# Query stage of a transformer kernel: normalised rows split in bf16 and transposed by DMA, in place of TensorE turns

## The chip, the cores and the metric

The kernel runs on one core of a Trainium2 chip. The metric is the device time of one execution in microseconds (us). The kernel before takes 1279.76 us, the median of three runs (1277.89 to 1282.87).

## The reference

`x` has two batches of 512 rows of 1024 numbers. Four residual steps follow one another, each on layer-normalised rows:

```python
x = x + tanh(g_xattn[0]) * quantised_matmul(layernorm(x), ctx)
x = x + tanh(g_ffn[0])   * (layernorm(x) @ W_org.T + mixed_lora(layernorm(x)))
x = x + tanh(g_xattn[1]) * cross_attention(layernorm(x), ctx)      # 32 heads, 8 key/value heads
x = x + tanh(g_ffn[1])   * two_of_three_experts(layernorm(x))
```

The change lies between the second step and the queries of the third, `layernorm(x) @ Wq`.

## The kernel before, in words

All products in fp32 accuracy are made of three bf16 products: an operand is split in a high part (its bf16 rounding) and a low part (what is left, in bf16), and `triple` (L621) multiplies high by high, high by low and low by high. A row tile is 128 rows of `x`; there are eight of them (`TT` = 8, four for each batch, `TB` = 4). `X` holds the rows in fp32 in their natural layout, a row to a partition. A product contracts over partitions, so the normalised rows have to stand transposed: `XTh` and `XTl` hold the high and low parts with the 1024 columns cut into eight chunks of 128 that lie on the partitions, and the 1024 rows along the free axis of each chunk.

The stage of the second step goes tile by tile. TensorE (PE) runs `token_tile` (L797): 8 chunks of `W_org` and 4 of the low-rank path, 6 matmuls of 512 columns each, 72 in all, into a pair of PSUM banks that alternates with the tile. VectorE (DVE) adds the product to `X` (L1600), takes the mean and variance of the new rows (L1377 to L1384), gets the root from ScalarE (ACT, L1098), refines it (L1390 to L1396) and writes the normalised rows in fp32 to `xn[0]` or `xn[1]` (L1404). Then PE turns them: `turn_behind` (L695) makes eight fp32 transposes of 128x128 into banks 4 and 5 (L700); ACT writes the high part from the banks to `XTh` (L1194) and DVE the low part to `XTl` (L1518). The turn of a tile is placed in PE's order behind the products of the next tile, so that DVE has time for the rows; the loop that sets this order is `token_phase`, one on PE (L818) and one on DVE (L1592). ACT's part is `normalise_all` (L1197).

```python
with pe.Fori(0, TT // 2 - 1) as i:
    token_tile(2 * i + (m0 + 1), 2 * i + 1, 1, w_h, w_l, lora)
    turn_behind(2 * i + m0, 0)
```

Each engine takes its instructions in the written order and waits on semaphores. `turned` counts PE's turns, `t_hi` and `t_lo` the written high and low halves, `nat_mm` the finished products of a tile, `x_up` the updated halves of `X`.

Behind the last product PE goes on with the query items: item n makes 128 columns of the queries of one batch (48 matmuls; items 0 to 7 are batch 0). Items 0 and 1 (`Q_EARLY` = 2) stand between the last two turns, in `first_queries` (L847). From item 4 on (`Q_S`, L965; it is also the first that waits for the second four tiles) the matmuls of the attention's score maxima (`score_step`, L861, recorded at L867) are put between those of the items. ACT and DVE write an item's two parts (L1299, L1659), SyncE's queue (SP) sends them to `q_scr` in DRAM (L409) and brings them back in the layout of a head group (L422). SP also loads the weights of the output projection between them (L349), and GpSimd (POOL) splits these (L501, L503) before its sums of the attention's first group (L591).

Of the kernel before, what the change touches and what calls it, by code (L numbers as in the profile page):

```python
# [14 lines left out]
BF16 = mybir.dt.bfloat16  # L15
I32 = mybir.dt.int32
ALU = mybir.AluOpType
# [99 lines left out]
def build(nc, x, ctx_nat, ctx_t, wts, lora_q, lora_keys, scalars, gate_w, w1, b1, w2, b2, out):  # L117
    with ExitStack() as ctx:
# [3 lines left out]
        def sem(name):  # L122
            return ctx.enter_context(nc.semaphore(name))
# [79 lines left out]
        PS = [R[4][:, :].bitcast(F32)[:, i * REP * S:(i + 1) * REP * S] for i in range(2)] + [stage_pair[:, :]]  # L203
        o_raw = [stage_c[0][:, i * S:(i + 1) * S] for i in range(2)]
        p_sum = p_total[:, :]
        rec, onat = xn[1][:, 0:S], xn[1][:, S:]
        w1_h, w1_l, w2_h, w2_l = R[0], R[1], R[2], R[3]
        hid = R[5][:, :].bitcast(F32)
# [50 lines left out]
        x_pre = sem("x_pre")  # L259
        nat_mm = sem("nat_mm")  # L260
        x_up = sem("x_up")
        turned = sem("turned")
        t_hi = sem("t_hi")
        t_lo = sem("t_lo")
# [78 lines left out]
        def _(sp):  # L343
# [131 lines left out]
            for s in range(SLOTS):  # L475
                load_expert(W1_N(s) + KT, w2, e, 0, RING_E)
                if s == 0:
                    sp.wait_ge(turned, 3 * TT - 1)
                else:
                    sp.wait_ge(eo_done, 2 * TB * s)  # L480
                sp.dma_start(b2b[:, :], b2[bass.ds(e, 1), :].to_broadcast([P, D])).then_inc(b2_in, 16)
                load_expert(W1_N(s) + KT, w2, e, RING_E, KT)
                if s + 1 < SLOTS:
                    e = expert(s + 1)
                    load_expert(W1_N(s + 1), w1, e, 0, KT)
# [132 lines left out]
        def _(pe):  # L618
# [76 lines left out]
            def turn_behind(n, par):  # L695

                pe.wait_ge(xn_done, TT + n + 1)
                pe.wait_ge(t_lo, 2 * n)
                for k in range(KT):
                    mm = pe.transpose(bank[4 + k // 4][:, (k % 4) * P:(k % 4 + 1) * P], xn[par][:, k * P:(k + 1) * P],  # L700
                                      identf[:, :])
                mm.then_inc(turned, 1)
# [112 lines left out]
                                    False, j == JT - 1)  # L815
                mm.then_inc(nat_mm, 1)

            def token_phase(m0, w_h, w_l, lora, before_rest=lambda: None, before_last=lambda: None):  # L818
                token_tile(m0, 0, 0, w_h, w_l, lora)
                before_rest()  # L820
                with pe.Fori(0, TT // 2 - 1) as i:
                    token_tile(2 * i + (m0 + 1), 2 * i + 1, 1, w_h, w_l, lora)
                    turn_behind(2 * i + m0, 0)
                    token_tile(2 * i + (m0 + 2), 2 * i + 2, 0, w_h, w_l, lora)
                    turn_behind(2 * i + (m0 + 1), 1)
                token_tile(m0 + TT - 1, TT - 1, 1, w_h, w_l, lora)
                turn_behind(m0 + TT - 2, 0)
                before_last()
                turn_behind(m0 + TT - 1, 1)

            def query_item(item, steps=()):

# [13 lines left out]

            def first_queries():  # L847
                pe.wait_ge(wt_done, WT_AT["o"])
                pe.wait_ge(t_lo, 2 * (TT + TB))
                for item in range(Q_EARLY):  # L850
                    query_item(item)

            pe.wait_ge(cv_done, 4)
            pe.wait_ge(h_lo, JT + 1)
            pe.wait_ge(wt_done, WT_AT["q"])
            token_phase(TT, org_h, org_l, True, before_last=first_queries)


            pe.wait_ge(x_up, 4 * TT)
# [103 lines left out]

            for item in range(Q_EARLY, B * KT):
                if item == Q_S:  # L965
                    pe.wait_ge(t_lo, 4 * TT)
                if item == Q_TURN:
                    max_rows(0)
                query_item(item, scores_in(item))
# [7 lines left out]
                turn_behind(2 * TT + t, t % 2)  # L977

            def gate_logits(b):
                pe.wait_ge(t_lo, 2 * (2 * TT + TB * (b + 1)))  # L980
                pe.wait_ge(rt_read, b)
                for t in range(b * TB, (b + 1) * TB):
                    for k in range(KT):
                        cols = slice(k * D + t * P, k * D + (t + 1) * P)
                        e3 = slice(k * EXPERTS, (k + 1) * EXPERTS)
                        mm = triple([bank[6][:, t * EXPERTS:(t + 1) * EXPERTS]], XTh[:, cols], XTl[:, cols],
                                    [gwh[:, e3]], [gwl[:, e3]], k == 0, k == KT - 1)
                mm.then_inc(lg_mm, 1)
                pe.wait_ge(am_done, 4 * (b + 1))
                pe.matmul(bank[7][:, b * 2 * TB:(b + 1) * 2 * TB], onesf[:, :],  # L990
                          AM[:, b, :, :].rearrange("p a t -> p (a t)"), start=True, stop=True).then_inc(as_mm, 1)
# [39 lines left out]
            def second_layer(s):  # L1031
                for i in range(TB):
                    if not isinstance(s, int) or s > 0 or i >= 2:
                        pe.wait_ge(x_fin, 2 * TB * s + (2 * i - 2))
                    elif i == 0:
                        pe.wait_ge(t_lo, 6 * TT)
                    else:
                        pe.wait_ge(rt_read, B)
                    outs = [bank[4 + 2 * (i % 2)][:, :], bank[5 + 2 * (i % 2)][:, :]]
                    for halves in ((0,), (1,)) if i == TB - 1 else ((0, 1),):  # L1040
                        for f in range(KT):
                            if i == 0:
                                pe.wait_ge(e_lo, KT * s + (f + 1))
                                pe.wait_ge(wt_done, W1_N(s) + (KT + f + 1))
                            cols = slice(f * S + i * P, f * S + (i + 1) * P)
                            mm = triple([outs[h] for h in halves], HT_h[:, cols], HT_l[:, cols],
                                        [w2_h[:, f * D + h * HALF:f * D + (h + 1) * HALF] for h in halves],
                                        [w2_l[:, f * D + h * HALF:f * D + (h + 1) * HALF] for h in halves],
                                        f == 0, f == KT - 1)
                        mm.then_inc(b_half if halves == (0,) else b_mm, 1)  # L1050
# [26 lines left out]
        def _(act):  # L1077
# [105 lines left out]
            def normalise(n, t, par, sums, before_turn=lambda: None, rooted=False):  # L1183
# [5 lines left out]
                    act.wait_ge(abs_done, t + 1)  # L1189
                    act.activation(junk, xn[par][:, :], ACT.Abs, accum_out=rowabs[:, t:t + 1]).then_inc(abs_done, 1)  # L1190
                before_turn()
                act.wait_ge(turned, n + 1)
                for i in range(2):
                    act.activation(xt_tile(XTh, t, i), bank[4 + i][:, :].rearrange("p (k n) -> p k n", k=4),  # L1194
                                   ACT.Copy).then_inc(t_hi, 1)

            def normalise_all(n0, sums):  # L1197
                with act.Fori(0, TT // 2) as i:
                    for j in range(2):
                        normalise(2 * i + (n0 + j), 2 * i + j, j, sums)  # L1200

            def scale_rows(t):

# [42 lines left out]
            lora_exp(1)  # L1246
            for u in range(JT, B * JT):
                hidden_out(u)
            normalise_all(TT, False)

            def row_out(g):
                act.wait_ge(nm_turned, g + 1)
# [101 lines left out]
        def _(dve):  # L1354
# [55 lines left out]
                dve.wait_ge(clip, n + 1)  # L1410
                dve.tensor_scalar(dst, buf, MAGIC, MAGIC + MID, ALU.add, ALU.subtract).then_inc(done, 1)

            def normalise(n, xt, par, free):
                statistics(n, xt, par)
                apply(n, xt, par, free)

            def x_tile(t):
                return lambda h: X[:, t * D:(t + 1) * D] if h is None else X[:, t * D + h * HALF:t * D + (h + 1) * HALF]

# [94 lines left out]
            def lo_parts(n, t):  # L1514

                for i in range(2):
                    dve.wait_ge(t_hi, 2 * n + (i + 1))
                    dve.tensor_tensor(xt_tile(XTl, t, i), bank[4 + i][:, :].rearrange("p (k n) -> p k n", k=4),  # L1518
                                      xt_tile(XTh, t, i), ALU.subtract).then_inc(t_lo, 1)

# [68 lines left out]
            for u in range(JT, B * JT):  # L1589
                hidden_lo(u)  # L1590

            def token_phase(m0, gain, sums):  # L1592

                with dve.Fori(0, TT // 2) as i:
                    for j in range(2):
                        t, m = 2 * i + j, 2 * i + (m0 + j)
                        dve.wait_ge(nat_mm, m + 1)
                        for h in range(2):
                            xh = X[:, bass.ds(t * D + h * HALF, HALF)]
                            dve.scalar_tensor_tensor(out=xh, in0=bank[2 * j + h][:, :], scalar=gain, in1=xh,  # L1600
                                                     op0=ALU.mult, op1=ALU.add).then_inc(x_up, 1)
                        dve.wait_ge(x_up, 2 * (m + 1))

                        def free(m=m, t=t):
                            dve.wait_ge(turned, m - 1)
                            if sums:
                                dve.wait_ge(abs_done, t + 1)

                        normalise(m + TT, lambda h, t=t: X[:, bass.ds(t * D, D)] if h is None
                                  else X[:, bass.ds(t * D + h * HALF, HALF)], j, free)  # L1610
                        lo_parts(m, t)

            token_phase(TT, tg[:, 2:3], False)

            def invert(g, quarter):
                cols = slice(quarter * S // 4, (quarter + 1) * S // 4)
# [56 lines left out]
            def output_norm(t, after_statistics):  # L1673
# [10 lines left out]

                def free():
                    if t >= 2:
                        dve.wait_ge(turned, m - 1)
                        dve.wait_ge(abs_done, t)
                    elif t == 1:
                        dve.wait_ge(o_lo, GROUPS)  # L1690
                    else:
                        dve.wait_ge(st_mm, STEPS * GROUPS)
# [200 lines left out]
```

## Time and profile before

| what | before |
|---|---|
| median of three runs | 1279.76 us |
| the profiled execution | 1279.76 us |
| its span on the core | 1277.9 us |
| mean granted TensorE clock | 0.992 of full speed |

The span is the time from the first to the last instruction of the profiled execution; the remaining 1.9 us lie around it. The rows further down give times from the span's start.

### The profile page before, as it was taken

Reading aid. Unit: us, or ns where it says so; the run is one execution under the profiler, and the core shown is the slowest. Engines: PE = TensorE matmul, PEld = TensorE weight load, DVE = VectorE, ACT = ScalarE, POOL = GpSimd, SP = SyncE. Lnnn points to the kernel's source line nnn. Section 1 sums busy time; section 2 is a strip of 40 time slices with the busy share of each in tenths; the row PEclk is TensorE's granted clock in tenths of the full one; section 3 lists DMA queues with packets and bytes.
Section 4 is the critical chain, followed back from the end, with each engine's and each line's share of the span. In section 5 each row is a group of like instructions: output and inputs, shape, how many; then the busy total and the mean of one; then the engine's idle time right before and its main releaser. Section 6 shows DMA issues by size and latency. Waiting matters only on the chain.

```text
span 1277.9 us, 17619 instructions
## 1 busy us (share of the span) xinstructions
PE 1241.7 (97%) x6696; PEld 532.0 (42%) x6696; DVE 817.8 (64%) x1433; ACT 487.6 (38%) x853; POOL 680.5 (53%) x300
## 2 busy tenths in 40 slices
PE   8997889999999999999999999999999999999998
PEld 6564444444444422222222222234554444444444
DVE  7877931233356678899989998626556855737632
ACT  3569321011111167777777777753163010010000
POOL 6004994800014378888889888981072653534510
PEclk9998989999999999999999999999999999999999
DMA  9464232300033235454545453431163342533301
GB/s 352 143 198 148 78 122 64 100 0 0 11 107 104 77 75 118 90 114 107 114 90 114 104 118 86 99 79 21 54 195 98 103 158 87 179 100 99 115 9 57
DMA packets 44523, 130.69 MB, mean 102 GB/s; under 512 B 6816, under 2 KB 17056, under 8 KB 40352
## 3 DMA queue, kind: packets, MB, share of 16 engines
q1 hardware_dynamic: 37392, 91.93, 22.3%
q0 software_dynamic: 4608, 33.56, 13.0%
q10 hardware_dynamic: 2448, 4.20, 0.9%
q8 instruction: 47, 0.77, 0.2%
q14 instruction: 28, 0.23, 0.1%
HBM read 85.49 MB, written 10.49 MB: 75 GB/s over the span
## 4 chain that ended last, share of the span: by engine, by line
PE 75%; DVE 12%; issue 2%; ACT 1%; DMA 1%; POOL 1%; SPq 0%; POOLq 0%; DVEq 0%; ACTq 0%
PE bank L625 45%; PE bank L880 9%; DVE mxp L1631 7%; PE bank L912 7%; PE bank L867 6%; PE bank L949 5%; DVE xn L1621 2%; PE bank L700 1%; PE bank L712 1%; DVE XTl L1518 1%; DVE X L1528 0%; POOL R L591 0%; DMA stage_pair<-wts_in 0%; DVE stats L1377 0%; ACT XTh L1127 0%
## 5 line engine op out<-in xcount | busy, mean ns | idle before, releaser
L1631 DVE TENSOR_REDUCE mxp<-bank 128x1 f32<-128x512 f32 x512 | 320.5, 680 | 60.8 <-PE bank L867 60.5
L1280 ACT ACTIVATE R<-bank 128x512 f32<-128x512 f32 x512 | 273.9, 601 | 116.1 <-PE bank L949 112.9
L625 PE MATMUL bank<-XTh,R 128*128 128x512 bf16 x896 | 278.5, 380 | 0.0
L591 POOL TENSOR_TENSOR R<-R 128x2048 f32<-128x2048 f32 x48 | 218.7, 4556 | 35.4 <-ACT R L1280 28.2
L625 PE MATMUL bank<-R 128*128 128x512 bf16 x960 | 209.2, 379 | 0.0
L625 PE MATMUL bank<-XTl,R 128*128 128x512 bf16 x448 | 170.4, 380 | 0.0
L613 POOL TENSOR_TENSOR R<-stage_pair,R 128x1024 bf16<-128x1024 f32 x32 | 75.0, 2359 | 144.9 <-DVE R L1780 86.5
L625 PEld LDWEIGHTS bank<-R 128*128 128x128 bf16 (+1 forms) x960 | 94.0, 98 | 113.2
L867 PE MATMUL bank<-R 96*128 96x512 bf16 x352 | 134.6, 383 | 4.9 <-DVE mxp L1631 3.0
L880 PE MATMUL bank<-R,stage_c 128*32 128x512 f32 x1024 | 137.2, 608 | 0.5 <-ACT R L1280 0.5
L949 PE MATMUL bank<-R 98*128 98x512 bf16 x352 | 134.2, 381 | 1.9 <-ACT R L1280 1.9
L625 PEld LDWEIGHTS bank<-XTh,R 128*128 128x128 bf16 x896 | 87.9, 98 | 105.7 <-issue 1.7
L501 POOL TENSOR_TENSOR R<-stage_pair,zero 128x1024 f32 (+1 forms) x35 | 67.5, 1930 | 92.3 <-DMA stage_pair<-wts_in 76.1
L613 POOL TENSOR_TENSOR R<-stage_c,R 128x1024 bf16<-128x1024 f32 x32 | 73.6, 2312 | 53.6 <-DVE R L1780 50.2
L1338 ACT ACTIVATE R<-bank,b1t 128x512 f32<-128x512 f32 x32 | 21.9, 687 | 206.5 <-PE bank L625 206.5
L1518 DVE TENSOR_TENSOR XTl<-bank,XTh 128x512 bf16<-128x512 f32 (+1 forms) x48 | 30.7, 681 | 82.2 <-ACT XTh L1194 80.0
L867 PEld LDWEIGHTS bank<-R 96*128 96x128 bf16 x352 | 34.1, 97 | 112.9 <-DVE mxp L1631 85.5
L503 POOL TENSOR_TENSOR R<-stage_pair,R 128x1024 f32 (+1 forms) x35 | 75.1, 2146 | 5.3 <-POOL R L501 4.7
L1621 DVE RECIPROCAL xn<-p_total 128x128 f32<-128x128 f32 x64 | 59.3, 938 | 27.9 <-POOL xn L573 27.9
L591 POOL TENSOR_TENSOR stage_pair<-R 128x2048 f32<-128x2048 f32 x16 | 73.6, 4602 | 4.2 <-ACT R L1280 3.1
L912 PE MATMUL bank<-R,XTh 128*128 128x512 bf16 x256 | 69.7, 379 | 0.0
L1832 DVE SCALAR_TENSOR_TENSOR X<-xn,TV,X 128x512 f32<-128x512 f32 x32 | 67.4, 2147 | 0.1
(194 smaller groups left out, 1530.0 us busy)
## 6 DMA issues: line engine op xcount, KB each, us to landing
stage_pair<-wts_in SPq DMA_DIRECT2D x35, 512.0 KB, 3.6
R<-R POOLq DMA_DIRECT2D x16, 1024.0 KB, 6.9
stage_pair<-R POOLq DMA_DIRECT2D x16, 1024.0 KB, 7.1
stage_pair<-w_in SPq DMA_DIRECT2D x32, 512.0 KB, 3.5
stage_c<-w_in SPq DMA_DIRECT2D x32, 512.0 KB, 3.6
R<-q_scr SPq DMA_DIRECT2D x48, 128.0 KB, 2.4
XTh<-ctx_t_in SPq DMA_DIRECT2D x11, 512.0 KB, 8.0
XTh<-ctx_nat_in SPq DMA_DIRECT2D x9, 512.0 KB, 4.5
```

Of the source, the lines that this page charges most:

```text
L501: pool.tensor_tensor(hi, stage_w[stage][:, :], zero[:, :].to_broadcast([P, D]), ALU.add).then_inc(wt_hi, 1)
L503: pool.tensor_tensor(lo, stage_w[stage][:, :], hi, ALU.subtract).then_inc(wt_done, 1)
L591: pool.tensor_tensor(PS[(0, 1, 2, 1)[j]], PB[2 * j % 4], PB[2 * j % 4 + 1], ALU.add).then_inc(p_add, 1)
L613: pool.tensor_tensor(lo[:, cols], stage_e[(n - N_WT) % RING_E][:, :], hi[:, cols], ALU.subtract).then_inc(wt_done, 1)
L625: mm = pe.matmul(o, a, m, start=first and a is ah and bs is bh, stop=last and a is al)
L867: pe.matmul(bank[s_bank(u)][:, :], QS[g % 3][0:96, h * S + qt * P:h * S + (qt + 1) * P], KS[g % 3][0:96, kh * HALF:(kh + 1) * HALF], start ...
L880: mm = pe.matmul(out_bank[h * HD:(h + 1) * HD, :], weights, probs[:, h * S:(h + 1) * S], start=first, stop=last)
L912: mm = pe.matmul(outs[h], a[i][:, cols], b[i][:, k * D + h * HALF:k * D + (h + 1) * HALF], start=k == 0 and i == 0, stop=k == KT - 1 and i ...
L949: pe.matmul(bank[t_bank(g, t)][:, :], KS[g % 3][0:98, kt * P:(kt + 1) * P], QS[g % 3][0:98, h * S:(h + 1) * S], start=True, stop=True).the ...
L1280: act.activation(PB[kt % 4][:, h * S:(h + 1) * S], bank[t_bank(g, t)][:, :], ACT.Exp, scale=float(HD) ** -0.5).then_inc(exp_done, 1)
L1621: dve.reciprocal(rec[:, cols], p_sum[:, cols]).then_inc(rec_done, 1)
L1631: dve.tensor_reduce(mxp[head // REP % 2][:, m, n // 2, n % 2:n % 2 + 1], bank[s_bank(u)][:, :], AX.X, ALU.max).then_inc(s_max, 1)
```

## The change

The eight turns of this stage, with their order on PE, are taken out. DVE writes the normalised rows in fp32 to `xn[0]` alone. ACT makes their high part in natural layout (`nat_h`), DVE the low part (`nat_l`); both lie in the bytes of `xn[1]`. ACT issues two DMA transposes for each tile from its own queue, one of 128 rows by 1024 bf16 numbers (256 KB) for each part, straight to `XTh` and `XTl`. PE waits for the transposes of tiles 0 to 3 ahead of query item 0, and for those of tiles 4 to 7 ahead of item 4. The loops over the tiles on the three engines are written out (in the diff, `org_turned` and `first_queries` are PE's, `rows_turned` ACT's, `org_norm` DVE's). Later waits on `turned` and `t_lo` count eight tiles less.

```diff
+        nat_h, nat_l = (xn[1][:, :].bitcast(BF16)[:, i * D:(i + 1) * D] for i in range(2))
...
-            def token_phase(m0, w_h, w_l, lora, before_rest=lambda: None, before_last=lambda: None):
...
+            def org_turned(tiles):
+                for t in tiles:
+                    pe.wait_ge(hi_t[t], 16)
+                    pe.wait_ge(lo_t[t], 16)
...
             def first_queries():
                 pe.wait_ge(wt_done, WT_AT["o"])
-                pe.wait_ge(t_lo, 2 * (TT + TB))
+                org_turned(range(TB))
...
-            token_phase(TT, org_h, org_l, True, before_last=first_queries)
+            for t in range(TT):
+                token_tile(TT + t, t, t % 2, org_h, org_l, True)
+            first_queries()
...
                 if item == Q_S:
-                    pe.wait_ge(t_lo, 4 * TT)
+                    org_turned(range(TB, TT))
...
+            def rows_turned(t):
+                root(2 * TT + t, t % 2)
+                act.wait_ge(xn_done, 2 * TT + t + 1)
+                if t > 0:
+                    act.wait_ge(hi_t[t - 1], 16)
+                act.activation(nat_h, xn[0][:, :], ACT.Copy).then_inc(nat_hi, 1)
+                act.wait_ge(nat_hi, t + 1)
+                act.dma_start_transpose(out=per_tile(XTh)[:, :, t * P:(t + 1) * P], in_=nat_h).then_inc(hi_t[t], 16)
+                act.wait_ge(nat_lo, t + 1)
+                act.dma_start_transpose(out=per_tile(XTl)[:, :, t * P:(t + 1) * P], in_=nat_l).then_inc(lo_t[t], 16)
...
+            def org_norm(t):
+                m = TT + t
+                dve.wait_ge(nat_mm, m + 1)
...
+                dve.tensor_scalar(xn[0][:, :], x_tile(t)(None), mv[t % 2][:, 0:1], v[:, 5:6], ALU.subtract,
+                                  ALU.mult).then_inc(xn_done, 1)
+                dve.wait_ge(nat_hi, t + 1)
+                if t > 0:
+                    dve.wait_ge(lo_t[t - 1], 16)
+                dve.tensor_tensor(nat_l, xn[0][:, :], nat_h, ALU.subtract).then_inc(nat_lo, 1)
```

## Rows read from the trace of the kernel before

**Rows 1.** The page: span, and TensorE's busy time, share and instructions.

```profile
span 1277.9 us, 17619 instructions
PE 1241.7 (97%) x6696; PEld 532.0 (42%) x6696; DVE 817.8 (64%) x1433; ACT 487.6 (38%) x853; POOL 680.5 (53%) x300
```

**Rows 2.** The chain of waits from 225 to 480: start, us, what.

```profile
249.71 0.87 PE bank L700 x8
250.59 15.54 PE bank L625 x72
266.13 0.87 PE bank L700 x8
267.00 15.54 PE bank L625 x72
...
348.19 0.87 PE bank L700 x8
349.07 10.36 PE bank L625 x48
359.43 0.89 PE bank L700 x8
...
369.62 2.56 DMA R<-q_scr
372.23 0.39 PE bank L867
```

**Rows 3.** Windows, whole stage and one period: PE, PEld, DVE, ACT, POOL, clock, DMA share, GB/s.

```profile
250.59:267.00 16.41, 16.41 (x81) 7.96 (x80) 5.86 (x15) 1.29 (x3) 2.03 (x1) 1.00 0.00 1
...
252.00:348.00 96.00, 96.00 (x466) 46.08 (x465) 34.66 (x90) 10.49 (x19) 0.62 (x1) 1.00 0.00 0
```

**Rows 4.** The instructions of L700 in this stage: duration ns, first and last start.

```profile
L700 PE MATMUL bank<-identf,xn x64: 272/273/273, 249.6 to 360.0; 128*128 128x128 f32 x64
```

**Rows 5.** The chain of the whole span, output stage, whose tiles are written out.

```profile
880.81 10.36 PE bank L912 x48
892.04 10.36 PE bank L912 x48
```

**Rows 6.** The timeline of tile 0's rows on DVE, and of its turn's results.

```profile
234.33 1.41 DVE L1600 SCALAR_TENSOR_TENSOR X<-bank,tg,X 128x512 f32 x2 [14.12 <-PE bank L625]
...
238.81 1.49 DVE L1404 TENSOR_SCALAR xn<-X,mv,lnv 128x1024 f32 x1
...
250.72 1.08 ACT L1194 ACTIVATE XTh<-bank 128x512 f32 x2 [12.99 <-PE bank L700]
...
251.48 1.29 DVE L1518 TENSOR_TENSOR XTl<-bank,XTh 128x512 f32 x2 [11.18 <-ACT XTh L1194]
...
257.06 0.81 DVE L1404 TENSOR_SCALAR xn<-X,mv,lnv 128x1024 f32 x1
```

**Rows 7.** Lines L1090 (ACT) and L1364 (DVE): split of a 128x1024 fp32 tile in SBUF, ns.

```profile
L1090 ACT ACTIVATE R<-stage_c x5: 1039/1040/1057, 7.5 to 77.3; 128x1024 bf16<-128x1024 f32 x5
...
L1364 DVE TENSOR_TENSOR R<-XTh,R x11: 1210/1218/3150, 12.6 to 89.5; 128x1024 bf16<-128x1024 f32 x11
```

**Rows 8.** DMA issues: out<-in, queue, count, KB each, median us to landing.

```profile
R<-q_scr SPq DMA_DIRECT2D x48, 128.0 KB, 2.4
...
y_out<-X ACTq DMA_DIRECT2D x16, 256.0 KB, 2.0
...
R<-row_h SPq DMA_DIRECT2D x16, 4.0 KB, 1.7
```

**Rows 9.** DMA queues, SP's: packets, MB, time as a share of 16 engines' span.

```profile
q1 hardware_dynamic: 37392, 91.93, 22.3%
```

**Rows 10.** Timelines of DVE, SP and PE between the last tile and the first score.

```profile
361.19 1.29 DVE L1518 TENSOR_TENSOR XTl<-bank,XTh 128x512 f32 x2 [4.84 <-ACT XTh L1194]
362.75 0.91 DVE L1651 MEMSET R<- 2x1024 bf16 x1 [0.27 <-issue]
363.82 0.91 DVE L1651 MEMSET R<- 2x1024 bf16 x1 [0.16 <-issue]
364.90 0.91 DVE L1651 MEMSET stage_c<- 2x1024 bf16 x1 [0.16 <-issue]
365.84 0.69 DVE L1659 TENSOR_TENSOR R<-bank,R 128x512 bf16<-128x512 f32 x1
...
366.56 0.82 SPq L409 DMA_DIRECT2D q_scr<-R  x2
...
372.23 0.39 PE L867 MATMUL bank<-R 96*128 96x512 bf16 x1 [0.28 <-DMA R<-q_scr]
```

**Rows 11.** Timelines of SP, POOL and PE where the queries end.

```profile
447.05 0.45 SPq L349 DMA_DIRECT2D stage_pair<-wts_in  x1
...
450.85 1.89 POOL L501 TENSOR_TENSOR R<-stage_pair,zero 128x1024 f32 x1 [8.14 <-DMA stage_pair<-wts_in]
...
455.00 8.98 POOL L591 TENSOR_TENSOR R<-R 128x2048 f32<-128x2048 f32 x2
...
446.24 0.39 PE L867 MATMUL bank<-R 96*128 96x512 bf16 x1 [1.41 <-DVE R L1659]
460.28 0.39 PE L949 MATMUL bank<-R 98*128 98x512 bf16 x1 [1.94 <-ACT R L1280]
```

More of the change, by code:

```diff
@@ L261, in build @@
         x_up = sem("x_up")
+        nat_hi = sem("nat_hi")
+        nat_lo = sem("nat_lo")
+        hi_t = [sem(f"hi_t{t}") for t in range(TT)]
+        lo_t = [sem(f"lo_t{t}") for t in range(TT)]
         turned = sem("turned")
@@ L477, in _ @@
                 if s == 0:
-                    sp.wait_ge(turned, 3 * TT - 1)
+                    sp.wait_ge(turned, 2 * TT - 1)
                 else:
@@ L697, in turn_behind @@
                 pe.wait_ge(xn_done, TT + n + 1)
-                pe.wait_ge(t_lo, 2 * n)
+                pe.wait_ge(t_lo, 2 * (n if n < TT else n - TT))
                 for k in range(KT):
@@ L816, in token_tile @@
                 mm.then_inc(nat_mm, 1)
-            def token_phase(m0, w_h, w_l, lora, before_rest=lambda: None, before_last=lambda: None):
[L819 to L829, printed above, removed]
+            def org_turned(tiles):
+                for t in tiles:
+                    pe.wait_ge(hi_t[t], 16)
+                    pe.wait_ge(lo_t[t], 16)
             def query_item(item, steps=()):
@@ L979, in gate_logits @@
             def gate_logits(b):
-                pe.wait_ge(t_lo, 2 * (2 * TT + TB * (b + 1)))
+                pe.wait_ge(t_lo, 2 * (TT + TB * (b + 1)))
                 pe.wait_ge(rt_read, b)
@@ L1035, in second_layer @@
                     elif i == 0:
-                        pe.wait_ge(t_lo, 6 * TT)
+                        pe.wait_ge(t_lo, 4 * TT)
                     else:
@@ L1191, in normalise @@
                 before_turn()
-                act.wait_ge(turned, n + 1)
+                act.wait_ge(turned, n - TT + 1)
                 for i in range(2):
@@ L1195, in normalise @@
                                    ACT.Copy).then_inc(t_hi, 1)
[L1197 to L1200, printed above, removed]
+            def rows_turned(t):
[8 more added lines that the diff above has]
+                act.dma_start_transpose(out=per_tile(XTl)[:, :, t * P:(t + 1) * P], in_=nat_l).then_inc(lo_t[t], 16)
             def scale_rows(t):
@@ L1248, in _ @@
                 hidden_out(u)
-            normalise_all(TT, False)
+            for t in range(TT):
+                rows_turned(t)
             def row_out(g):
@@ L1411, in clip_round @@
                 dve.tensor_scalar(dst, buf, MAGIC, MAGIC + MID, ALU.add, ALU.subtract).then_inc(done, 1)
-            def normalise(n, xt, par, free):
-                statistics(n, xt, par)
-                apply(n, xt, par, free)
             def x_tile(t):
@@ L1516, in lo_parts @@
                 for i in range(2):
-                    dve.wait_ge(t_hi, 2 * n + (i + 1))
+                    dve.wait_ge(t_hi, 2 * (n if n < TT else n - TT) + (i + 1))
                     dve.tensor_tensor(xt_tile(XTl, t, i), bank[4 + i][:, :].rearrange("p (k n) -> p k n", k=4),
@@ L1590, in _ @@
                 hidden_lo(u)
[L1592 to L1613, printed above, removed]
+            def org_norm(t):
+                m = TT + t
+                dve.wait_ge(nat_mm, m + 1)
+                for h in range(2):
+                    xh = X[:, t * D + h * HALF:t * D + (h + 1) * HALF]
+                    dve.scalar_tensor_tensor(out=xh, in0=bank[2 * (t % 2) + h][:, :], scalar=tg[:, 2:3], in1=xh,
+                                             op0=ALU.mult, op1=ALU.add).then_inc(x_up, 1)
+                dve.wait_ge(x_up, 2 * (m + 1))
+                statistics(m + TT, x_tile(t), t % 2)
+                v = lnv[t % 2]
+                root_inverse(m + TT, t % 2)
+                if t == 0:
+                    dve.wait_ge(turned, TT)
+                else:
+                    dve.wait_ge(nat_lo, t)
+                dve.tensor_scalar(xn[0][:, :], x_tile(t)(None), mv[t % 2][:, 0:1], v[:, 5:6], ALU.subtract,
[4 more added lines that the diff above has]
+                dve.tensor_tensor(nat_l, xn[0][:, :], nat_h, ALU.subtract).then_inc(nat_lo, 1)
+            for t in range(TT):
+                org_norm(t)
             def invert(g, quarter):
@@ L1686, in free @@
                     if t >= 2:
-                        dve.wait_ge(turned, m - 1)
+                        dve.wait_ge(turned, m - TT - 1)
                         dve.wait_ge(abs_done, t)
```

## The prediction

> **What bounds the kernel now.** I began with the page: PE is busy for 1241.7 of 1277.9 us [rows 1], so a stage can end earlier only where PE's own order gets shorter or an idle piece of PE goes. Then I read the chain of waits around the change [rows 2]. From 249.71 to 360.3 it lies on PE without a break: 72 matmuls of a token tile in 15.54 us, a turn of eight transposes in 0.87, the next tile. The windows say the same of the whole stage [rows 3]: PE 96.00 of 96.00 us, one period 16.41 = 15.54 + 0.87, granted clock 1.00 (the upper level, 2.4 GHz); DVE works 5.9 us of a period, ACT 1.3 to 2.6, and the DMA engines stand at 0.00. So PE alone sets this stage, and the others have some 10 us of slack in each period.
>
> **What is removed.** The eight turns are 64 transposes [rows 4]. Their busy time in the row is modelled and overlaps, so I take their price from the chain: seven turns of 0.87 and the last of 0.89, between query items [rows 2]. 7 x 0.87 + 0.89 = 6.98 us, all on PE. The other halves of the turn, ACT's 1.08 us and DVE's 1.29 us for a tile [rows 6], were hidden and save nothing on the path.
>
> **PE's new order.** The products of tile 0 end at about 234.2, where DVE starts on them [rows 6]. Tile t then ends at 234.2 + 15.54 t, tile 7 at 343.0 (before: 348.19, the start of the turn behind it). Call this E. Items 0 to 3 are 4 x 5.18 us (10.36 for two), so item 4 starts at E + 20.7 = 363.7, against 370.7 before. Everything below asks whether the new path keeps that date. Written-out code in place of the loop I cost at nothing: the output stage is written out and its tiles follow with no gap but the turn (892.04 - 880.81 = 11.23 = 10.36 + 0.87) [rows 5].
>
> **The new path of one tile, counted from the end of its products.** DVE's update, statistics and root up to the start of the normalised rows took 4.64 us for tile 0 (234.17 to 238.81), the rows 0.81 where POOL is quiet [rows 6]: 5.5. ACT's split of a 128x1024 tile is 1.04 us and DVE's low part 1.22, by the same shapes elsewhere [rows 7]: the high part is there at +6.6 and the low part at +7.9. With its two issues ACT has little more to do than in a period of before, and DVE's one subtraction takes the place of two; both are hidden by PE's 15.54.
>
> **The transposes.** No row of before shows one, so the time from issue to landing is bounded. Low end 2.0 us: the same 256 KB from ACT's queue [rows 8]. High end: the destination of a transpose lies in runs of 128 numbers, 256 bytes, so 256 KB are 1024 pieces, 64 for each of 16 engines. A packet of SP's queue, mostly far larger, took 0.223 x 16 x 1277.9 / 37392 = 0.122 us [rows 9]; 64 of these are 7.8 us, and with the 1.7 us of a 4 KB copy inside SBUF [rows 8] it is 9.5 us. I take 4.8: twice the 2.4 us in which 128 KB in rows of 1 KB came back [rows 8], the nearest in piece size among rows of that bulk. The DMA engines are free for it [rows 3]. A pair at 4.8 is 9.6 us even if the two run one after the other, below the period of 15.54, so no backlog grows; for tile 7 the high part lands at E + 11.4 and the low part at E + 16.2, ahead of E + 20.7. Price on the path: nothing. At 9.5 it is not covered (the rivals). The Trainium skill, Advanced Engine Details and Errata, X-Bar Transpose, has transposing DMAs of this chip as fast as plain ones; that would be the low end, and the sum would be the same.
>
> **The added waits and who stands behind them.** ACT waits between its two issues for DVE's low part; behind it stands only the next root, and at the end the copy of item 0. DVE waits for the low transpose of the tile before; behind it stands the next update of X, for which PE waits only two tiles later. After tile 7 DVE clears three small rows, 3.1 us from the first to the end of the third [rows 10], so it is ready for the first query part at E + 11.0. From that part's start (365.84) to the first score (372.23) the trace shows 6.4 us through SP and two copies [rows 10]; in the new order that is E + 17.4, against a first score due at E + 21.4. So this wait, which cost PE 0.28 us [rows 10], goes too, with 4.0 us to spare. ACT's two issues stand ahead of its copy of item 0 (some 0.6 us, half of the pair in [rows 6]); they begin at E + 6.6, and that copy has to be done by E + 15.0, so each may last 3.9 us. A plain issue of SP took 0.41, two in 0.82 [rows 10]; I take nothing for the issues, and for longer ones there is rival 2. PE itself gets eight semaphore waits ahead of item 0 and eight ahead of item 4. Low end: nothing, since the period of before shows no gap with three waits in it [rows 3]. High end: 16 x 0.16 us, the gap that DVE has between two cleared rows [rows 10], 2.6 us. I take nothing, as these semaphores have long been raised and matmuls are queued. SP's and POOL's orders keep their place; only their waits for the products come 5 us sooner.
>
> **What comes next.** Where the queries end, the chain goes through the last low part, SP's last weight load (447.05), POOL's split (450.85) and its first sum (455.00); PE waits 1.41 and 1.94 us there [rows 11]. Every one of these is started by the query items, the load by its place behind the query writes, so the whole piece moves with them, and so do the attention and the experts.
>
> **The sum.** 6.98 + 0.28 = 7.3 us. The profiled execution takes 1279.76 us, 1277.9 of it span, and is also the median. 1279.76 - 7.3 = 1272.5 us, 0.57% less. What a measurement of this kernel can tell from no change is about 0.5%, or 6.4 us: the whole gain is hardly larger, so even a right forecast may come out as no change.
>
> **Rivals.**
> 1. *The transposes become the bound (slower).* The place is the DMA queue of ACT, where high and low of eight tiles follow one another. Tile 0's first issue is at 234.2 + 6.6 = 240.8; with S for a pair, strictly one after the other, the last lands at 240.8 + 8 S, and item 4 can start only then. Up to S = 15.4 nothing is lost; the gain is used up at S = 16.2 (370.7), 8.1 us for each; from there it is slower. With my high end, S = 19, it lands at 392.8, 29.1 late: 1279.8 - 7.0 + 29.1 = 1302. For it: nothing in the trace shows how fast a transpose runs, and the pieces are small. Against: the idle DMA engines, and the 2.0 us of the row with the same bytes [rows 8]. The Trainium skill, VectorE: DVE Perf Modes, The three transpose paths, speaks against the change: it gives 1309 ns for one 128x128 block by DMA and advises TensorE where PSUM will do. By its figure a transpose of eight blocks one by one would be 10.5 us, S = 20.9, and the estimate 1317; no row here shows the block's price.
> 2. *A short wait at the tail.* The transposes keep up, but tile 7's last one, or ACT's long issues ahead of item 0's copy, or the sixteen waits, hold items 0 to 4 by 2 to 5 us: 1275 to 1277. If high and low overlap at 7.8 us of work each, the low part of tile 7 lands at E + 6.6 + 15.6 + 1.7 = E + 23.9, 3.2 late: 1276. For it: from E to item 4 there are only 20.7 us. Against: at 4.8 there are 4.5 to spare.
> 3. *The gain is given back later.* If the piece from 446 to 460 hung on POOL or on a load with a date of its own, PE would wait there 7 us more: 1279.5. For it: PE waits there for ACT, which waits for POOL [rows 11]. Against: POOL had itself waited 8.14 us for the load, and the load for the queries.
>
> **How the numbers follow.** The forecast has 0.72, rival 1 0.13, rival 2 0.10, rival 3 0.05. The forecast's own spread is that of the runs shown, 2 below and 3 above, so some two thirds of its 0.72 lie below 1273.4: faster 0.48 with a little of rival 2. The rest of the forecast and rivals 2 and 3 are the same: 0.39. Slower is rival 1: 0.13. The range is 1269 to 1281: the forecast less 3 for spread, up to rival 3 and its spread; rival 1 is what it leaves out.
>
> **What would show it.** Right: the chain lies on L625 in pieces of 15.54 us with nothing between tiles, item 4 starts near 363.7, PE's granted clock in the stage stays 1.00, and PE waits for no transpose. Each pair lands within 15 us of its issue. Wrong: PE idle ahead of item 4 with a DMA into XTh or XTl as releaser (rivals 1 and 2; where each tile's pair takes longer than the period, DVE and ACT wait for it in every tile), ACT rows in which the issue itself takes microseconds, or an idle time near 440 that is 7 us longer than before (rival 3).

## The result, and the profile after

The changed kernel takes 1274.03 us against 1278.77 of before in the same comparison, a ratio of 0.9952 (0.9939 to 0.9964): 0.48% less, where 0.57% was forecast. (The two medians alone are 4.74 us or 0.37% apart; the ratios here and below compare all executions that count, and are not quotients of the medians.) One of its seven executions took 2564.01 us, in the slow state and for a reason that no trace shows, and is not in the ratio. The other six lie between 1271.19 and 1276.52 us; the two shortest have a mean granted clock of 0.993, the two longest of 0.989. The profiled execution is the longest of the six, 1276.52 us, 1274.7 of it span. First the page: span, busy times, and ACT's DMA queue (packets, MB, share).

```profile
span 1274.7 us, 17083 instructions
PE 1233.0 (97%) x6548; PEld 526.5 (41%) x6632; DVE 819.0 (64%) x1425; ACT 484.3 (38%) x842; POOL 680.8 (53%) x300
...
q10 hardware_dynamic: 19344, 8.40, 2.6%
```

The DMA issues of the transposes, with the median us to landing:

```profile
XTh<-xn ACTq DMA_TRANSPOSE x8, 3.3
XTl<-xn ACTq DMA_TRANSPOSE x8, 3.2
```

A transpose of 256 KB lands some 3.3 us after its issue. The timelines of ACT, DVE and PE from the end of tile 7's products to the first score:

```profile
347.92 1.06 ACT L1203 ACTIVATE xn<-xn 128x1024 bf16<-128x1024 f32 x1 [1.82 <-DVE xn L1612]
349.00 1.25 ACTq L1205 DMA_TRANSPOSE XTh<-xn  x1
350.29 1.36 ACTq L1207 DMA_TRANSPOSE XTl<-xn  x1
351.75 0.60 ACT L1307 ACTIVATE R<-bank 128x512 bf16<-128x512 f32 x1 [2.78 <-issue]
...
342.69 1.41 DVE L1602 SCALAR_TENSOR_TENSOR X<-bank,tg,X 128x512 f32<-128x512 f32 x2 [7.99 <-PE bank L630]
...
349.01 1.23 DVE L1617 TENSOR_TENSOR xn<-xn 128x1024 bf16<-128x1024 f32 x1 [1.12 <-ACT xn L1203]
...
353.59 1.29 DVE L1666 TENSOR_TENSOR R<-bank,R 128x512 bf16<-128x512 f32 x2
...
364.50 0.38 PE L867 MATMUL bank<-R 96*128 96x512 bf16 x1
```

DVE starts on tile 7 at 342.69 and started on tile 0 at 233.91: 15.54 us for a tile, the period without its turn. The low transpose, issued at 350.29, lands near 353.5, some 10 us ahead of item 4. The first score runs at 364.50 with no idle time noted; in [rows 10] it stood at 372.23 behind a wait. What PE waits for in the whole span (us in total, times, longest) has no transpose in it, but a row that before lacks, the last one here:

```profile
PE bank L949 <- ACT R L1288: 2.6, 3, 2.0
...
PE bank L867 <- DVE R L1666: 1.4, 1, 1.4
...
PE bank L880 <- DMA stage_pair<-R: 1.0, 1, 1.0
```

So the stage came out as forecast, and the missing part was lost later. The table shows where. It splits each span at three points that every profile has: DVE's start on tile 0, the first score, and the first turn of the output stage (in [rows 2, 6, 10] the first two are 234.33 and 372.23; the third is at 868.51 before and 863.60 after):

| kernel | to tile 0 | stage: to the first score | attention: to the first output turn | rest |
|---|---|---|---|---|
| before | 234.33 | 137.90 | 496.28 | 409.39 |
| changed | 233.91 | 130.59 | 499.10 | 411.10 |
| transposes left out (first experiment) | 233.60 | 130.60 | 497.58 | 411.12 |
| turns kept (second) | 233.84 | 137.58 | 496.83 | 409.45 |
| transposes three times (third) | 235.55 | 161.44 | 497.82 | 411.09 |
| early loads (fourth) | 233.47 | 130.59 | 493.81 | 409.43 |
| changed, once more (fifth) | 233.47 | 130.59 | 497.53 | 411.11 |
| before with early loads (sixth) | 233.60 | 138.72 | 493.19 | 411.09 |
| transposes twice (seventh) | 233.50 | 130.88 | 497.63 | 411.09 |
| early loads, once more (eighth) | 232.63 | 130.59 | 493.82 | 411.16 |

Against before the changed kernel gains 7.31 us in the stage and loses 2.82 in the attention and 1.71 behind it; with 0.42 before the stage that is the 3.2 us between the spans. The second profile of the same kernel (fifth experiment) loses 1.25 and 1.72 and is 5.2 us shorter than before. The 1.7 us behind the attention come and go: of two profiles of the kernel with early loads one has 409.43 there and the other 411.16.

A part of the loss is seen in the windows around the hand-over from the queries to the attention, with the granted clock in the third column from the end. Before:

```profile
450.00:455.00 5.00, 5.00 (x31) 1.55 (x24) 4.38 (x9) 3.28 (x7) 3.98 (x2) 1.00 0.03 7
455.00:460.00 5.00, 3.34 (x19) 0.78 (x17) 4.21 (x7) 2.27 (x5) 5.00 (x3) 1.00 0.00 0
460.00:465.00 5.00, 4.72 (x17) 1.18 (x17) 2.01 (x4) 2.67 (x7) 4.68 (x2) 0.66 0.01 2
```

The changed kernel, and a window of its output stage:

```profile
450.00:455.00 5.00, 3.01 (x15) 0.79 (x15) 2.33 (x5) 1.72 (x5) 5.00 (x2) 0.89 0.01 3
455.00:460.00 5.00, 5.00 (x16) 1.09 (x15) 2.37 (x5) 2.37 (x4) 2.31 (x2) 0.50 0.39 79
460.00:465.00 5.00, 5.00 (x27) 1.61 (x29) 4.28 (x7) 3.71 (x8) 3.94 (x1) 0.93 0.65 131
...
910.00:920.00 10.00, 9.78 (x83) 5.93 (x81) 7.77 (x34) 1.29 (x3) 0.00 (x0) 0.83 0.30 107
```

In both kernels PE stands idle for some 2 us, waiting for ACT, which waits for POOL's first sum (1.94 in [rows 11], 1.99 after), and behind that its clock falls to the lower level, 1.2 GHz. Before, this takes (1 - 0.66) x 5 = 1.7 us; after, (0.11 + 0.50 + 0.07) x 5 = 3.4 in this profile. The window from 910, where the clock of before stands at 1.00, takes another 1.7.

### The profile page after: what moved, and what is told of

It reads as the page before. It is cut to its first block, busy times and chain, and to the rows that moved or that the text cites. A ratio compares the mean times of both kernels' runs of the same rounds, so it can differ in the third digit from the quotient of the medians.

```text
span 1274.7 us, 17083 instructions
## 1 busy us (share of the span) xinstructions
PE 1233.0 (97%) x6548; PEld 526.5 (41%) x6632; DVE 819.0 (64%) x1425; ACT 484.3 (38%) x842; POOL 680.8 (53%) x300
## 4 chain that ended last, share of the span: by engine, by line
PE 73%; DVE 12%; issue 2%; POOL 2%; ACT 1%; DMA 1%; SPq 0%; POOLq 0%; DVEq 0%; ACTq 0%
PE bank L630 46%; PE bank L880 9%; DVE mxp L1638 7%; PE bank L867 6%; PE bank L949 5%; PE bank L912 5%; DVE xn L1628 2%; POOL R L596 1%; PE bank L717 1%; PE bank L705 1%; DVE XTl L1522 1%; DMA stage_pair<-R 1%; DVE X L1532 0%; POOL stage_pair L596 0%; DVE stats L1385 0%
## 5 line engine op out<-in xcount | busy, mean ns | idle before, releaser
L630 PE MATMUL bank<-XTh,R 128*128 128x512 bf16 x873 | 272.5, 381 | 0.8
L630 PE MATMUL bank<-XTl,R 128*128 128x512 bf16 x441 | 167.8, 381 | 0.8 <-issue 0.2
L630 PEld LDWEIGHTS bank<-R 128*128 128x128 bf16 x960 | 93.9, 98 | 113.3
L630 PEld LDWEIGHTS bank<-XTl,R 128*128 128x128 bf16 x448 | 44.0, 98 | 52.5 <-issue 0.8
```

The source lines that it names most:

```text
L630: mm = pe.matmul(o, a, m, start=first and a is ah and bs is bh, stop=last and a is al)
```

## The experiments

**1. The transposes left out.**

```diff
-                act.dma_start_transpose(out=per_tile(XTh)[:, :, t * P:(t + 1) * P], in_=nat_h).then_inc(hi_t[t], 16)
-                act.wait_ge(nat_lo, t + 1)
-                act.dma_start_transpose(out=per_tile(XTl)[:, :, t * P:(t + 1) * P], in_=nat_l).then_inc(lo_t[t], 16)
...
-                    pe.wait_ge(hi_t[t], 16)
-                    pe.wait_ge(lo_t[t], 16)
+                    pe.wait_ge(nat_lo, t + 1)
```

> The sixteen DMA transposes are left out, so the queries are made of older rows; the splits on ACT and DVE stay, and PE waits for them alone. Theory (the transposes are hidden and cost nothing on the path): the time of the changed kernel, 1274 us, a ratio to before of 0.994 to 0.997. Rival (they hold up items 0 to 4 or the copies of the queries behind them): 2 to 5 us less than the changed kernel, a ratio of 0.990 to 0.993.

Measured: 1275.12 us, 0.9959 (0.9942 to 0.9976). Its stage takes 130.60 us against 130.59 with them. In the stage the sixteen transposes cost nothing, not a tenth of a microsecond, and the losses behind it stay without them: 497.58 and 411.12 in the table. They are no effect of the transposes.

**2. The turns kept beside the transposes.**

```diff
+            def idle_turn():
+                for k in range(KT):
+                    pe.transpose(bank[4 + k // 4][:, (k % 4) * P:(k % 4 + 1) * P], identf[:, :], identf[:, :])
...
                 token_tile(TT + t, t, t % 2, org_h, org_l, True)
+                if t > 0:
+                    idle_turn()
             first_queries()
+            idle_turn()
```

> The changed kernel with eight turns of a constant left in PE's order at the old places; nobody reads or waits for them. Theory (the gain is PE's own time for the turns): 7.0 us more than the changed kernel, the time of before, a ratio of 0.998 to 1.002. Rival (the gain comes from DVE and ACT no longer waiting for the turns, or from the order of the waits): the time of the changed kernel, 0.994 to 0.997.

Measured: 1279.43 us, 0.9989 (0.9977 to 1.0002), with a stage of 137.58 us: 6.99 above the changed kernel, against the 6.98 of the sum. Eight turns that nobody waits for bring back the time of before, so the gain is PE's own time and no other engine's.

**3. Each transpose three times, one after the other.** Between the repeats ACT waits for the landing; the waits of the others count to 48.

```diff
+                act.dma_start_transpose(out=per_tile(XTh)[:, :, t * P:(t + 1) * P], in_=nat_h).then_inc(hi_t[t], 16)
+                act.wait_ge(hi_t[t], 16)
...
```

> Each transpose is issued three times, each after the one before it has landed: six in a row for a tile, some 20.5 us at 3.3 us each with the waits, against a period of 15.5. Theory (the prediction's sum for a slow pair, 240.8 + 8 S against 363.7): item 4 starts some 41 us late, 1300 to 1325 us. Rival (slack elsewhere in the stage takes it up, since PE needs the transposes only for the queries): 1274 to 1285 us.

Measured: 1308.56 us (two runs), 1.0222 (1.0195 to 1.0250). ACT's timeline of one tile, and last PE's row of the start of item 4:

```profile
280.57 1.06 ACT L1203 ACTIVATE xn<-xn 128x1024 bf16<-128x1024 f32 x1 [1.83 <-DVE xn L1620]
281.66 1.25 ACTq L1205 DMA_TRANSPOSE XTh<-xn  x1
284.73 1.25 ACTq L1207 DMA_TRANSPOSE XTh<-xn  x1
287.80 1.25 ACTq L1209 DMA_TRANSPOSE XTh<-xn  x1
289.09 1.36 ACTq L1211 DMA_TRANSPOSE XTl<-xn  x1
292.33 1.25 ACTq L1213 DMA_TRANSPOSE XTl<-xn  x1
295.40 1.25 ACTq L1215 DMA_TRANSPOSE XTl<-xn  x1
...
391.92 0.58 PE L630 MATMUL bank<-XTh,R 128*128 128x512 bf16 x1 [20.34 <-DVE R L1674]
```

A tile takes 18.1 us here, its first issue to that of the next (263.52 to 281.66), more than the period. PE works on to item 4 and stands there for 20.34 us; the trace names DVE, but ACT's last issue is at 388.63 and its fellows land 3.0 to 3.1 us behind theirs, so it lands at about 391.7, just ahead of PE's start. That is rival 1, made by hand: from the first issue, 242.74, eight times 18.1 us give 387.5, and two slower tiles on the way (20.8 and 19.9 us) most of the rest. Item 4 starts 28 us later than the 363.7 of the forecast, and not the 41 that were expected, since a tile takes 18.1 us and not 20.5.

The windows where this run passes from the queries to the attention, and PE's row of the wait there:

```profile
485.00:490.00 5.00, 3.03 (x17) 0.95 (x17) 2.41 (x6) 2.76 (x7) 5.00 (x2) 1.00 0.02 3
490.00:495.00 5.00, 5.00 (x30) 1.52 (x30) 4.28 (x8) 3.44 (x8) 4.23 (x3) 1.00 0.52 105
...
486.97 0.39 PE L949 MATMUL bank<-R 98*128 98x512 bf16 x1 [2.13 <-ACT R L1296]
```

PE waits there as long as in the other profiles, 2.13 us, and the clock stays at 1.00; in the profile of before it fell behind the same wait. So the wait is not followed by a low clock in every execution.

**4 and 8. Earlier loads of the next weights**, to see what the hand-over costs. The load of the output projection's weights goes ahead of the query writes of its item.

```diff
-                queries_out(b, c)
                 if c % 2 == 1:
                     load_weights(WT_AT["o"] + item // 2, 1)
+                queries_out(b, c)
```

> The changed kernel with each load of the output projection's weights issued ahead of the query writes of its item, not behind them, so that POOL's last split ends some 5 us sooner. Theory (the part of the forecast gain that is missing went where the queries end: PE waits there for POOL, and the granted clock falls behind that wait for a longer stretch than before): the wait of 1.9 us and the low clock after it go, 1268 to 1272 us, a ratio of 0.991 to 0.994, and a granted clock of 1.00 from 440 to 470. Rival (the clock falls whatever PE does there): 1.9 us less than the changed kernel at most, 1272 to 1274 us, with the low clock still there.

> The changed kernel with the early loads once more, beside the changed kernel on the same chip. Theory: 3 to 5 us less than the changed kernel, a ratio to before of 0.991 to 0.994. Rival: at most 1.9 us less.

Measured: 1270.46 us, 0.9931 (0.9911 to 0.9950), and beside the changed kernel on one chip 1270.27 us, 0.9924 (0.9902 to 0.9947) against 1275.02 and 0.9959. In the fourth's profile POOL's first sum starts at 443.98, not 447.30, and waits for ACT, no longer for the load; PE has no wait there and its clock stays up. Its windows:

```profile
450.00:455.00 5.00, 5.00 (x30) 1.55 (x30) 4.21 (x8) 3.29 (x8) 4.68 (x2) 1.00 0.02 3
455.00:460.00 5.00, 5.00 (x31) 1.41 (x29) 4.60 (x8) 3.98 (x8) 4.90 (x2) 1.00 0.90 184
```

POOL's timeline, the first sum:

```profile
443.98 4.54 POOL L596 TENSOR_TENSOR R<-R 128x2048 f32<-128x2048 f32 x1 [2.72 <-ACT R L1288]
```

Its attention is 3.72 us shorter than that of the fifth's profile: the wait of 2.0 and the 1.7 us of low clock behind it. The theory holds for the hand-over, and this version is shorter than both kernels. The eighth's profile has the clock at 1.00 from 435 to 475 as well, and an attention of 493.82; it has its 1.7 us of low clock between 850 and 870.

**5. The changed kernel once more**, unchanged.

> The changed kernel itself, on the chip of the next three, so that they have it beside them. Theory (its gain is the 7 us of the turns less what the low clock takes where the queries end, and that varies from run to run): 1272 to 1277 us, a ratio to before of 0.994 to 0.997, the shorter runs with the higher mean clock. Rival (the full 7.3 us, and the first measurement was low by chance): a ratio of 0.993 to 0.995.

Measured: 1275.02 us, 0.9959 (0.9947 to 0.9972); over its runs the mean granted clock has a median of 0.990, over those of before 0.992. In its profile the clock falls to the lower level at the hand-over for as long as in that of before, and again from 910:

```profile
450.00:455.00 5.00, 2.99 (x13) 0.63 (x13) 1.72 (x4) 1.70 (x4) 5.00 (x2) 0.78 0.01 3
455.00:460.00 5.00, 5.00 (x27) 1.60 (x29) 4.01 (x7) 3.67 (x7) 2.59 (x3) 0.88 0.52 105
...
910.00:920.00 10.00, 9.86 (x41) 4.23 (x41) 8.16 (x32) 2.32 (x5) 0.00 (x0) 0.83 0.50 184
```

(0.22 + 0.12) x 5 is the 1.7 us of before. So the longer fall in the first profile belongs to that execution; that the change lengthens the fall, as was supposed ahead of the fourth experiment, is not borne out. The gain again stays short of 0.57%.

**6. The early loads in the kernel before.** The same edit.

> The kernel before with each load of the output projection's weights issued ahead of the query writes of its item. Theory (before pays for the same hand-over, a wait of 1.9 us and some 1.7 us of low clock behind it): 3 to 4 us less than before, a ratio of 0.997 to 0.998. Rival (the early loads help the changed kernel alone): the time of before.

Measured: 1276.60 us, 0.9975 (0.9962 to 0.9989). Before pays for the hand-over too: its attention is 3.1 us shorter with the edit. It gains less in all, 2.75 us by the medians against the 3 to 4 expected, since its first score now waits 1.09 us for the query copies behind the load (138.72), and its profile has 1.7 us of low clock in the output stage.

**7. Each transpose twice.** The edit of the third, with one repeat.

> Each transpose issued twice, the second after the first has landed: some 12.5 us for a tile, below the period of 15.5. Theory (a tile's transposes cost nothing as long as they keep up with PE): tile 7's last one lands some 19.5 us after its products, still ahead of item 4 at 20.7, but ACT's copies of the queries come some 6 us later: the changed kernel's time to 2 us more. Rival (any second transpose costs its time on the path): 20 us or more on top.

Measured: 1275.68 us, 0.9968 (0.9954 to 0.9982), with a stage of 130.88 us, 0.29 above. Tile 7's last transpose is issued at 356.15, ahead of item 4 by more than the 3.2 us to its landing. Twice the transposes are still hidden.

## Why the prediction was right, and where it was short

- **What bounds the stage, and the turns.** Right. PE alone; 6.98 us for eight turns, 6.99 measured by putting them back.
- **PE's new order and the wait at the first score.** Right: 6.98 + 0.28 = 7.3 forecast, 7.31 found between DVE's start on tile 0 and the first score. The sixteen waits of PE cost nothing that the trace shows.
- **The new path.** Splits right to 0.2 us: with E = 342.5 the high part is there at E + 6.4, the low issue at E + 7.8 and the first query part at E + 11.1, against 6.6, 7.9 and 11.0. ACT's issues were mis-sized: 1.25 to 1.36 us each, not 0.41; they were covered, as their limit of 3.9 said.
- **The transposes.** Bounds of 2.0 to 9.5, taken 4.8, measured 3.3. The high end failed in the price of a piece: ACT's queue has 16,896 packets more than the 2,448 it had before, and its share rose from 0.9% to 2.6%, so a packet of 256 bytes took 0.017 x 16 x 1274.7 / 16896 = 0.02 us, not the 0.122 of SP's larger ones. The low end failed too: a transpose took 3.3 us to landing, a plain DMA of the same bytes from the same queue (to DRAM) 2.0. The Trainium skill's equal speed of transposing and plain DMAs (Advanced Engine Details and Errata, X-Bar Transpose) is therefore not met here. The Trainium skill's 1309 ns for a block (VectorE: DVE Perf Modes, The three transpose paths), taken eight times, is not what eight blocks in one DMA cost here either. The advice of the Trainium skill to take TensorE where PSUM will do (VectorE: DVE Perf Modes, Rules for kernel authors) did not hold in this stage, where PE was the bound.
- **What comes next.** This step failed in its size: the later stages did not simply move with the queries. The forecast left the clock behind PE's wait at the hand-over out of account, and it took no other clock loss and no other landing times for the POOL sums as possible. The runs show three things there, of which before has only the first. The low clock at the hand-over takes 1.7 us in the profile of before and 1.7 to 3.4 in those of the changed kernel. A low clock in the output stage takes 1.7 in every profile without the turns but one, but also in the sixth experiment's, which has the turns on PE. And 1.25 us go in the attention's last group: of the 32 DMAs that add up POOL's sums the third from the end lands late. Its landing in the changed kernel, and in the kernel before:

```profile
L599 POOL DMA_DIRECT2D stage_pair<-R x1: 867/867/867, 828.6 to 828.6; - x1
...
DMA to landing us min/median/max: 8.7/8.7/8.7
```

```profile
L594 POOL DMA_DIRECT2D stage_pair<-R x1: 865/865/865, 835.2 to 835.2; - x1
...
DMA to landing us min/median/max: 7.0/7.0/7.0
```

  POOL's next sum waits for it, no later group makes up for it, and PE ends up waiting for the last DMA (1.0 us in the list above). It is late in all seven profiles without the turns, the one without the transposes among them (8.7 each time), and less so in the three with turns on PE (7.0 before, 7.2 with the turns put back, 7.8 in the sixth). An earlier date of the attention is not the reason: in the third experiment the first score comes at 396.99, later than before, and the DMA still takes 8.7 us. The DMA queues show what is different. During the late landing in the changed kernel, and during that of the same DMA in the kernel before:

```profile
q0 software_dynamic: 144, 1.05, 59.6%
q8 instruction: 1, 0.02, 0.7%
q14 instruction: 1, 0.01, 0.2%
```

```profile
q0 software_dynamic: 144, 1.05, 73.0%
```

  Two queues of the kind that the profile calls instruction each move a packet while the late DMA is under way, and none does in the other case. The ten profiles have 320 of these DMAs. In 193 of them no such packet falls between issue and landing, and they land in 6.9 to 7.1 us; in 127 one does, and all 102 that took 7.2 us or more (up to 9.2) are among these. So late landings go with instruction loads, which fall on other DMAs when the code is another one: the slowest of the 32 (9.2 us) is the 7th before and the 23rd in the changed kernel. No run moved a load by itself, and the other 25 DMAs with such a packet landed in 6.9 to 7.1 us, so what makes a load costly stays open.
- **The rivals.** Rival 1 did not come; its sum did, nearly, when each transpose was issued three times. Rival 2 did not come, even with twice the transposes. Rival 3 named the right place, the piece from 446 to 460, with a wrong mechanism: nothing there had a date of its own, but PE's idle time was followed by a stretch of low clock, in all profiles with this wait but one, and of varying length.
- **The size.** The time lies 1.5 us above the forecast. The gain is real, as the interval of the ratio ends at 0.9964, but it stays just under the 0.5% that the prediction named as what can be told from no change. It had given no change 0.39 and faster 0.48, so the less likely of the two came. That the total comes so near is in part luck: counted from the 1278.77 of before in this comparison, and not from 1279.76, the forecast would have been 1271.5 and the miss 2.6 us.
- What stays open is why the clock falls for longer in one execution than in another and in one not at all, and why it falls in the output stage of some profiles. Whether the change brings that second fall is not shown.

## What to carry to other kernels

Work that a bounding engine does for layout alone can go to an idle DMA queue. In this stage it was worth its time on that engine to a tenth of a microsecond; the condition is that the transfers of one tile fit its period with the last tile's tail counted. A gain of half a per cent has to be followed to the end of the span, stage by stage, between points that every profile has: here 7.3 us were won and 3 to 4.5 of them given back 80 us and more later. A short idle time of TensorE costs more than itself where the granted clock falls behind it; taking it away (here by moving one load ahead of two stores) gave another 4.8 us by the medians, 3.7 of them in the attention. A change of code can also shift what it does not touch: here the instruction loads fell on other DMAs.

## What the runs showed of the hardware that was not expected

- A DMA transpose of 128x1024 bf16 numbers inside SBUF lands in 3.3 us, and its issue holds ACT for 1.25 to 1.36 us, against 0.41 for a plain one of SP.
- At the hand-over, PE idle for 1.9 to 2.1 us is followed by 3.4 to 6.8 us at 1.2 GHz (1.7 to 3.4 us lost) in six profiles and by no fall in one, the third experiment's; in the three profiles without this idle time the clock there stays at 1.00.
- Of 32 equal DMAs of the sums most land in 7.0 us, some in 7.2 to 9.2. All of the late ones, 102 in ten profiles, have a packet of an instruction queue under way at the same time, and none of the 193 without one is late; the places are nearly the same in every run of a kernel and others when its code is another.
